# A first POOL instruction with immediate scalars at the start of the program, and beta*h ahead of G's low halves

## The chip, the cores and the metric

The kernel is one program on one core of a Trainium2 chip. The time is that of the device in microseconds, from the kernel's start to its end, the median over runs of the same program. The core has five engines, each with its own queue of instructions: TensorE (PE in the profile, PEld for its weight loads), VectorE (DVE), ScalarE (ACT), GpSimd (POOL) and SyncE (SP, which only starts transfers here). They wait for each other by semaphores alone.

## The reference

Token ids (16 sequences of 1024) are turned into hidden rows by a table look-up, a sum over 16 shifted positions and a tanh, then expanded to 1024 logits; a block of self-correlation and a linear layer with 16 low-rank updates follow, both on normed rows and both added to their input.

```python
x = concat of the 16 last tokens' rows of wte          # (16, 1024, 16 * 64)
h = tanh(x @ w1 + b1)
h = h @ w2 + b2                                        # (16, 1024, 1024)
h = h + attn(layernorm(h))    # autocorrelation by FFT, top 6 lags, softmax, weighted shifts
h = h + ffn(layernorm(h))     # x @ W.T + bias + sum_e coeffs*scales * (x @ A_e.T) @ Bf_e.T
```

The kernel uses that the largest lag is 0 by such a margin that the attention block returns its input (a verdict worked out at the end sends the program to a slow general path where that isn't so; it isn't taken here). Each output row is then `a * (h @ w2c + beta * (h @ G) + ...) + mean`, with G = w2c times (W and its low-rank updates) made once at the start, and `a` and `beta` for each row out of its variance, with two powers of -1/2.

## The kernel before

**Tiles and stages.** A sequence is a step of a pipeline with three stages: front (gather the rows of the table, transpose them, `conv_half` over the 16 shifts, tanh), mid (`transpose_h`, moments, variance, `a` and `beta`, `transpose_scaled`) and back (8 output tiles of 128 rows: `even_tile`, `four_rank_terms`, `odd_tile`). Step k does the front of sequence k, the middle of sequence k-1 and the back of k-2. The order on each engine is the order of the code. Steps 0 and 1 have no back; in them PE makes G with `weight_product(0..7)` and `low_rank_products`, in the open places of the front.

**POOL** (lines 408 to 451). Memsets, then it waits for the ids, copies a sequence's ids (`gather`, line 399) and issues 8 indirect gathers of 128 rows (`gather_rows`, line 403). Sequences 0, 1 and 2 are gathered in steps 0 and 1 ahead of the first middle. Then `var_eps` (line 431, the first `tensor_scalar` with immediate scalars), the power to -1/2 (433), five more to `beta` (443), and a copy of h to `h_all` (447). `minus_half` is the column of -0.5 that both powers read.

**SP** issues the weight loads wT in four parts: the first at once, the other three when sequence 0's eight gathers have landed (line 326).

**PE in step 1** (lines 1204 to 1216): `transpose_rows`, `transpose_h`, `weight_product(4)`, moments, `weight_product(5..7)`, `low_rank_products`, `conv_half(0)`, `transpose_scaled` (which needs beta*h), `conv_half(1)`. There is one bank for the convolution, so `conv_half(1)` waits until `add_shifts(0)` on DVE has read the first half (line 1180).

**DVE in step 1** (lines 873 to 903): the low halves of h, `g_lo_halves` (lines 749 and 751: G as fp32 less its rounded value, for the three-product form of the main matmuls; its rounded values are ACT's lines 580 and 581), `scale_h` (line 813 is beta*h, then five small ones that build `x_row`), `add_shifts(0)`. The second low half's row goes by SP into `extra` and is then copied three times (line 350), and the first `four_rank_terms` wait for these copies (line 1112).

## Time and profile before

| | before |
|---|---|
| median of 3 runs | 404.94 us (403.8 to 409.43) |
| the profiled execution | 404.97 us, of it a span of 403.1 us |
| PE busy | 382.9 us (95% of the span), 1908 instructions |
| DVE busy | 276.5 us (69%) |
| ACT busy | 246.3 us (61%) |
| POOL busy | 214.2 us (53%), of it 127.4 in the 128 gathers |
| granted clock of PE, mean | 0.987 |

The span runs from the first to the last instruction of the profiled execution; the time around it is 1.9 us. A clock of 1.00 is 2.4 GHz, 0.50 is 1.2 GHz. Busy time of matmuls counts their pipelined ends, so two busy times may overlap a little. Instructions that only wait or branch are not counted as busy and stand in no row.

### The profile page before, as it was taken

How to read it: one execution, taken by the hardware profiler on the slowest of the kernel's cores; microseconds unless marked ns; L12 is line 12 of the kernel's file. 1: busy time of each engine (PE TensorE's matmuls, PEld its weight loads, DVE VectorE, ACT ScalarE, POOL GpSimd, SP SyncE). 2: the span in 40 equal slices, each digit the busy share in tenths (PEclk: the TensorE clock that was granted, in tenths of full speed). 3: DMA queues.
4: the chain of work that ended last, by engine and by line, in shares of the span. 5: the costliest groups of instructions: out<-in, count | busy, mean ns of one | idle time of the engine just before them, and what ended most of it. 6: DMA issues, size and time to landing. Idle time of an engine off the chain costs nothing.

```text
span 403.1 us, 6527 instructions
## 1 busy us (share of the span) xinstructions
PE 382.9 (95%) x1908; PEld 278.7 (69%) x1908; DVE 276.5 (69%) x602; ACT 246.3 (61%) x362; POOL 214.2 (53%) x283
## 2 busy tenths in 40 slices
PE   2999699999999999999999999999999999999992
PEld 1554377777777777777777777777777777777661
DVE  2745438686777778686858677777858686866751
ACT  2524267676766675776667676667677666764641
POOL 6774626657374737466574737473856654412200
PEclk9999879999999999999999999999999999999998
DMA  8783005455565555555545556554565554555575
GB/s 212 238 329 118 5 17 210 161 228 179 215 227 212 196 179 213 201 211 199 230 143 228 202 218 224 195 208 163 213 217 213 182 229 149 212 204 208 211 312 213
DMA packets 27684, 79.86 MB, mean 198 GB/s; under 512 B 6186, under 2 KB 7482, under 8 KB 27668
## 3 DMA queue, kind: packets, MB, share of 16 engines
q1 hardware_dynamic: 22960, 75.18, 48.4%
q0 software_dynamic: 4096, 4.20, 4.8%
q10 hardware_dynamic: 612, 0.27, 0.4%
q8 instruction: 8, 0.13, 0.1%
q14 instruction: 8, 0.07, 0.1%
HBM read 12.40 MB, written 67.12 MB: 197 GB/s over the span
## 4 chain that ended last, share of the span: by engine, by line
PE 85%; POOL 5%; issue 3%; DMA 2%; DVE 2%; ACT 0%; DVEq 0%; POOLq 0%
PE o_ps L1092 46%; PE conv_ps L1183 14%; PE o_ps L1118 7%; PE conv_ps L1189 7%; POOL gathered L403 4%; PE sum_ps L1157 2%; PE sum_ps L1131 2%; PE et_ps L1137 2%; PE mix_ps L1169 2%; PE sum_ps L1169 2%; PE et_ps L1147 2%; DMA gathered<-in_wte,idx_now 1%; DMA ids_sb<-in_ids 1%; DVE obuf L711 1%; PE conv_ps L1077 0%
## 5 line engine op out<-in xcount | busy, mean ns | idle before, releaser
L403 POOL DMA_INDIRECT gathered<-in_wte,idx_now x128 | 127.4, 996 | 44.2 <-issue 34.4
L511 ACT ACTIVATE obuf<-o_ps,mean_sb,a_sb 128x512 f32<-128x512 f32 x128 | 99.7, 779 | 74.8 <-PE o_ps L1118 46.5
L711 DVE TENSOR_SCALAR obuf<-o_ps,a_sb,mean_sb 128x512 f32<-128x512 f32 x128 | 102.4, 809 | 57.6 <-PE o_ps L1092 33.1
L1092 PE MATMUL o_ps<-w_hi,u_hi 128*128 128x512 f32 x256 | 110.2, 430 | 0.0
L1092 PE MATMUL o_ps<-w_lo,u_hi 128*128 128x512 f32 x256 | 101.2, 395 | 0.0
L1092 PE MATMUL o_ps<-w_hi,u_lo 128*128 128x512 f32 x256 | 101.2, 395 | 0.0
L1183 PE MATMUL conv_ps<-et_hl,shift_hi 128*128 128x512 f32 x256 | 67.0, 405 | 0.0
L1092 PEld LDWEIGHTS o_ps<-w_hi,u_hi 128*128 128x128 f32 x256 | 48.1, 188 | 21.2 <-issue 12.3
L1183 PEld LDWEIGHTS conv_ps<-et_hl,shift_hi 128*128 128x128 f32 x256 | 49.2, 193 | 12.8 <-issue 1.1
L431 POOL TENSOR_SCALAR var_eps<-var 128x8 f32<-128x8 f32 x16 | 3.1, 196 | 100.8 <-DVE var L840 93.4
L1092 PEld LDWEIGHTS o_ps<-w_lo,u_hi 128*128 128x128 f32 x256 | 48.1, 188 | 11.5
L1092 PEld LDWEIGHTS o_ps<-w_hi,u_lo 128*128 128x128 f32 x256 | 48.3, 189 | 6.8
L534 ACT COPY odd<-conv_ps 64x512 f32<-64x512 f32 (+1 forms) x32 | 18.7, 584 | 40.7 <-PE conv_ps L1189 40.7
L790 DVE TENSOR_TENSOR hT<-conv_ps,odd 64x512 f32<-64x512 f32 x32 | 21.9, 683 | 28.1 <-ACT odd L534 27.6
L1189 PE MATMUL conv_ps<-et_hh,shift_lo 128*128 128x512 f32 x128 | 35.1, 396 | 0.0
L1118 PE MATMUL o_ps<-extra,xT 8*128 8x512 f32 x256 | 32.3, 495 | 0.1
L433 POOL TENSOR_TENSOR inv_std<-var_eps,minus_half 128x8 f32<-128x8 f32 x16 | 27.4, 1713 | 2.3 <-POOL var_eps L431 1.8
L1118 PEld LDWEIGHTS o_ps<-extra,xT 8*128 8x128 f32 x256 | 12.3, 181 | 23.6 <-issue 23.6
L1189 PEld LDWEIGHTS conv_ps<-et_hh,shift_lo 128*128 128x128 f32 x128 | 24.4, 190 | 5.7
L443 POOL TENSOR_TENSOR beta<-var_eps,minus_half 128x8 f32<-128x8 f32 x16 | 27.0, 1685 | 2.3 <-POOL var_eps L441 1.8
L539 ACT ACTIVATE hT<-hT,b_col 64x512 f32<-64x512 f32 x32 | 22.9, 716 | 6.9 <-DVE hT L790 6.6
L900 DVE TENSOR_TENSOR u_lo<-sum_ps,u_hi 64x512 fp32r<-64x512 f32 x32 | 22.1, 689 | 3.1 <-ACT u_hi L603 2.2
(132 smaller groups left out, 444.0 us busy)
## 6 DMA issues: line engine op xcount, KB each, us to landing
out<-obuf SPq DMA_DIRECT2D x63, 1024.0 KB, 4.0
h_all<-in_wT SPq DMA_DIRECT2D x4, 1024.0 KB, 6.5
gathered<-in_wte,idx_now POOLq DMA_INDIRECT x128
aT_sb<-in_aT SPq DMA_DIRECT2D x1, 1024.0 KB, 10.5
bfT_sb<-in_bfT SPq DMA_DIRECT2D x1, 1024.0 KB
obuf<-in_w SPq DMA_DIRECT2D x2, 256.0 KB
lagged<-xbar_twice SPq DMA_DIRECT2D x1, 512.0 KB
out<-obuf SPq DMA_DIRECT2D x1, 512.0 KB, 4.2
```

What stands on the lines that cost most here:

```text
L403: pool.indirect_dma_start(gathered[p][:, i, :], None, wte, bass.IndirectOffsetOnAxis(ap=idx_now[p][:, i:i + 1].bitcast(U32), axis=0),).the ...
L433: pool.tensor_tensor(inv_std[:, :], var_eps[:, :], minus_half[:, :], ALU.pow).then_inc(scal_step, 1)
L443: pool.tensor_tensor(beta[:, :], var2_eps[:, :], minus_half[:, :], ALU.pow).then_inc(scal_step, 1)
L511: nc.scalar.activation(obuf[:, q, i % 2, 0:512], o_ps[:, 2 * (i % 2), :], ACT.Identity, bias=mean_sb[pc][:, i:i + 1], scale=a_sb[pc][:, i: ...
L539: nc.scalar.activation(hT[u][rows, 0:HALF], hT[u][rows, 0:HALF], ACT.Tanh, bias=b1_col[rows, 0:1]).then_inc(tanh_done, 1)
L711: nc.vector.tensor_scalar(obuf[:, q, i % 2, 512:L], o_ps[:, 2 * (i % 2) + 1, :], a_sb[pc][:, i:i + 1], mean_sb[pc][:, i:i + 1], ALU.mult, ...
L790: nc.vector.tensor_tensor(hT[u][E * hh:E * hh + E, 0:HALF], conv_ps[0:E, :], odd[0:E, cols], ALU.add).then_inc(shifts_added, 1)
L900: nc.vector.tensor_tensor(tiles_of(u_lo[pb][E:P, :], odd_tiles), pair_bank(sum_ps, odd_tiles), tiles_of(u_hi[pb][E:P, :], odd_tiles).bitca ...
L1092: last = mm(o_ps[:, 2 * (i % 2) + n, :], lhsT, rhs[:, 512 * n:512 * (n + 1)], start=(i % 2 == 0 and f == 0), stop=(i % 2 == 1 and f == len ...
L1118: ins = mm(o_ps[:, k, :], xT[u][rows, P * q:P * (q + 1)], extra[rows, 512 * (k % 2):512 * (k % 2 + 1)], start=(k >= 2), stop=(k < 2))
L1183: mm(conv_ps[:, :], shift_hi[:, 2 * m:2 * m + 2, :], et_hl[u][:, col - 2 * m:col - 2 * m + HALF], start=(m == 0), stop=False)
L1189: last = mm(conv_ps[:, :], shift_lo[:, 2 * m:2 * m + 2, :], et_hh[u][:, col - 2 * m:col - 2 * m + HALF], start=False, stop=(m == J // 4 - 1))
```

## The change

Two things. On POOL, `minus_half` is no longer set by one memset to -0.5, but by a memset to 0 and a `tensor_scalar` (times 1.0, plus -0.5, both immediate) that waits for it. It stands in front of the other memsets, the ids and all gathers. A new semaphore `half_set` orders the two and the first power, so the step 1 middle has one more wait on it. On DVE, `scale_h` stands ahead of `g_lo_halves` in step 1.

```diff
             pool.memset(x_row[:, :, :, :].bitcast(F32), 0.0)
-            pool.memset(minus_half[:, :], -0.5)
+            pool.memset(minus_half[:, :], 0.0).then_inc(half_set, 1)
+            pool.wait_ge(half_set, 1)
+            pool.tensor_scalar(minus_half[:, :], minus_half[:, :], 1.0, -0.5, ALU.mult, ALU.add).then_inc(half_set, 1)
             pool.memset(g_ones[:, :], 1.0)
...
                     wait_alone(pool, scal_step, 7 * b + 1, pool_passed)
+                    if in_step(1, g, u):
+                        pool.wait_ge(half_set, 2)
                     pool.tensor_tensor(inv_std[:, :], var_eps[:, :], minus_half[:, :], ALU.pow).then_inc(scal_step, 1)
...
                 if in_step(1, g, u):
+                    scale_h()
                     g_lo_halves()
-                    scale_h()
                 if front:
                     add_shifts(0)
```

On POOL, at the start of the program, the order was this (`x_row`, `g_ones`, `cert_max` and `u_rows` are constants for later stages; the gathers of sequence 0 are the last rows).

```order
L408 MEMSET x_row 128x512
L409 MEMSET minus_half 128x8
L410 MEMSET g_ones 1x128
L411 MEMSET cert_max 128x8
L412 MEMSET u_rows 128x8
L414 MEMSET x_row 128x16x2 [waits zeros_set]
L399 COPY idx_now<-ids_sb 128x8 [waits ids_in]
L403 DMA gathered<-in_wte,idx_now 128x64 [waits idx_ready]
```

In the changed program the same place on POOL reads as follows (line numbers are those of the changed code).

```order
L409 MEMSET x_row 128x512
L410 MEMSET minus_half 128x8
L412 ISA
L412 TENSOR_SCALAR minus_half<-minus_half 128x8 [waits half_set]
L413 MEMSET g_ones 1x128
L414 MEMSET cert_max 128x8
L415 MEMSET u_rows 128x8
L417 MEMSET x_row 128x16x2 [waits zeros_set]
L400 COPY idx_now<-ids_sb 128x8 [waits ids_in]
L404 DMA gathered<-in_wte,idx_now 128x64 [waits idx_ready]
```

An instruction called ISA, which has no tiles, and the new TENSOR_SCALAR stand between the second memset and the third, ahead of the first gather.

On POOL, at the first middle (step 1), where sequence 2's gathers end and `beta` is worked out, the order was this.

```order
L403 DMA gathered<-in_wte,idx_now 128x64 [waits idx_ready]
L403 DMA gathered<-in_wte,idx_now 128x64 x7
L431 ISA
L431 TENSOR_SCALAR var_eps<-var 128x8 [waits var_ready]
L433 TENSOR_TENSOR inv_std<-var_eps,minus_half 128x8 [waits scal_step]
L435 TENSOR_SCALAR a_sb<-inv_std 128x8 [waits scal_step]
L437 TENSOR_TENSOR a_sq<-a_sb 128x8 [waits scal_step]
L439 TENSOR_TENSOR var<-a_sq,var 128x8 [waits scal_step]
L441 TENSOR_SCALAR var_eps<-var 128x8 [waits scal_step]
L443 TENSOR_TENSOR beta<-var_eps,minus_half 128x8 [waits scal_step]
L447 COPY h_all<-u_rows 128x512 [waits h_ready,g_done]
```

In the changed program the same stretch of POOL reads as follows.

```order
L404 DMA gathered<-in_wte,idx_now 128x64 [waits idx_ready]
L404 DMA gathered<-in_wte,idx_now 128x64 x7
L434 TENSOR_SCALAR var_eps<-var 128x8 [waits var_ready]
L438 TENSOR_TENSOR inv_std<-var_eps,minus_half 128x8 [waits half_set,scal_step]
L440 TENSOR_SCALAR a_sb<-inv_std 128x8 [waits scal_step]
L442 TENSOR_TENSOR a_sq<-a_sb 128x8 [waits scal_step]
L444 TENSOR_TENSOR var<-a_sq,var 128x8 [waits scal_step]
L446 TENSOR_SCALAR var_eps<-var 128x8 [waits scal_step]
L448 TENSOR_TENSOR beta<-var_eps,minus_half 128x8 [waits scal_step]
L452 COPY h_all<-u_rows 128x512 [waits h_ready,g_done]
```

The ISA instruction ahead of the first `var_eps` is gone, and the first power waits for one more semaphore.

On DVE, in step 1, from the low halves of h to the add of the first convolution half (line 749 is G's low half, 813 is beta*h, 790 the add), the order was this.

```order
L866 TENSOR_TENSOR u_lo<-hT,u_hi 64x512 [waits h_hi_kept]
L869 TENSOR_TENSOR u_lo<-hT 64x512 [waits h_hi_kept]
L749 TENSOR_TENSOR w_lo<-o_ps,w_hi 64x1024 [waits g_hi_set,row0_in]
L751 TENSOR_TENSOR u_lo<-o_ps,u_hi 1x1024 [waits g_hi_set]
L813 TENSOR_TENSOR u_rows<-u_rows,beta 128x512 [waits scal_step]
L815 RECIPROCAL inv_a<-a_sb 128x8
L816 CAST x_row<-beta 128x16x2
L818 CAST x_row<-inv_a 128x16x2 [waits x_step]
L820 TENSOR_TENSOR x_row<-beta,x_row 128x16 [waits x_step]
L822 TENSOR_TENSOR x_row<-inv_a,x_row 128x16 [waits x_step]
L790 TENSOR_TENSOR hT<-conv_ps,odd 64x512 [waits odd_kept]
```

In the changed program the same rows of DVE stand as follows.

```order
L871 TENSOR_TENSOR u_lo<-hT,u_hi 64x512 [waits h_hi_kept]
L874 TENSOR_TENSOR u_lo<-hT 64x512 [waits h_hi_kept]
L818 TENSOR_TENSOR u_rows<-u_rows,beta 128x512 [waits scal_step]
L820 RECIPROCAL inv_a<-a_sb 128x8
L821 CAST x_row<-beta 128x16x2
L823 CAST x_row<-inv_a 128x16x2 [waits x_step]
L825 TENSOR_TENSOR x_row<-beta,x_row 128x16 [waits x_step]
L827 TENSOR_TENSOR x_row<-inv_a,x_row 128x16 [waits x_step]
L754 TENSOR_TENSOR w_lo<-o_ps,w_hi 64x1024 [waits g_hi_set,row0_in]
L756 TENSOR_TENSOR u_lo<-o_ps,u_hi 1x1024 [waits g_hi_set]
L795 TENSOR_TENSOR hT<-conv_ps,odd 64x512 [waits odd_kept]
```

The six rows of `scale_h` have moved ahead of the two low halves, and the add still comes last.

## Rows read from the trace of the kernel before

**Rows 1.** The page's fourth part: shares of the chain that ended last, by engine.

```profile
PE 85%; POOL 5%; issue 3%; DMA 2%; DVE 2%; ACT 0%; DVEq 0%; POOLq 0%
```

**Rows 2.** The chain of waits, 0 to 70 us (start, us, what).

```profile
24.53 5.88 DMA gathered<-in_wte,idx_now
...
36.05 7.06 issue
...
64.61 1.84 PE conv_ps L1183 x8
66.45 0.95 PE conv_ps L1189 x4
```

**Rows 3.** The timeline of POOL (start, us, engine, line, operation, tiles; idle before).

```profile
1.19 0.10 POOL L409 MEMSET minus_half<- 128x8 f32 x1
...
1.57 0.13 POOL L414 MEMSET x_row<- 128x32 f32 x1
3.20 0.19 POOL L399 COPY idx_now<-ids_sb 128x8 int32<-128x8 int32 x1 [1.50 <-DMA ids_sb<-in_ids]
...
34.71 0.94 POOL L403 DMA_INDIRECT gathered<-in_wte,idx_now  x1 [0.30 <-issue]
43.11 0.19 POOL L431 TENSOR_SCALAR var_eps<-var 128x8 f32<-128x8 f32 x1 [7.46 <-issue]
...
382.57 0.38 POOL L463 PARTITION_ALL_REDUCE verdict<-verdict  x1 [7.34 <-DVE verdict L773]
```

**Rows 4.** Engines by stretch: busy of PE, PEld, DVE, ACT, POOL; clock, DMA share, GB/s.

```profile
0.00:5.00 5.00, 0.00 (x0) 0.00 (x0) 0.75 (x3) 0.00 (x0) 2.59 (x12) 1.00 0.60 170
5.00:9.00 4.00, 1.10 (x8) 0.94 (x8) 1.70 (x3) 2.12 (x4) 2.93 (x3) 1.00 1.19 278
36.00:43.00 7.00, 7.00 (x18) 2.48 (x17) 2.32 (x7) 0.14 (x1) 0.00 (x0) 1.00 0.02 5
47.80:54.60 6.80, 5.39 (x17) 4.62 (x18) 3.70 (x9) 2.47 (x4) 4.48 (x6) 0.50 0.17 31
372.00:383.00 11.00, 10.97 (x71) 6.78 (x69) 7.57 (x18) 6.52 (x10) 3.28 (x7) 1.00 0.49 194
```

**Rows 5.** The timeline of PE, 15 to 58 us.

```profile
16.73 0.66 PE L1147 MATMUL et_ps<-ident_sb,gathered 128*128 128x128 f32 x4
...
30.46 0.66 PE L1147 MATMUL et_ps<-ident_sb,gathered 128*128 128x128 f32 x4 [0.39 <-DMA gathered<-in_wte,idx_now]
...
44.46 1.09 PE L1189 MATMUL conv_ps<-et_hh,shift_lo 128*128 128x512 f32 x4
49.21 1.12 PE L1131 MATMUL sum_ps<-ident_sb,u_rows 128*128 128x128 f32 x4 [3.66 <-DVE u_rows L813]
...
56.89 0.51 PE L1118 MATMUL o_ps<-extra,xT 8*128 8x512 f32 x4
57.80 0.63 PE L1157 MATMUL sum_ps<-ident_sb,hT 128*128 128x128 f32 x4 [0.40 <-ACT hT L539]
```

**Rows 6.** The timeline of DVE, 45 to 50 us.

```profile
45.65 1.22 DVE L751 TENSOR_TENSOR u_lo<-o_ps,u_hi 1x1024 fp32r<-1x1024 f32 x1
48.08 1.08 DVE L813 TENSOR_TENSOR u_rows<-u_rows,beta 128x512 f32<-128x512 f32 x1 [1.20 <-POOL beta L443]
...
49.75 0.68 DVE L790 TENSOR_TENSOR hT<-conv_ps,odd 64x512 f32<-64x512 f32 x1
```

**Rows 7.** The timeline of ACT, the copy of the convolution bank.

```profile
45.58 0.58 ACT L534 COPY odd<-conv_ps 64x512 f32<-64x512 f32 x1 [0.69 <-PE conv_ps L1189]
```

**Rows 8.** The timeline of SP, its DMA issues.

```profile
15.34 1.41 SPq L314 DMA_DIRECT2D h_all<-in_wT  x3
...
48.57 2.12 SPq L350 DMA_DIRECT2D extra<-extra  x3
```

**Rows 9.** DMA issues of the first 15 us (KB each, median us to landing).

```profile
ids_sb<-in_ids SPq DMA_DIRECT2D x1, 64.0 KB, 2.4
...
pad_col<-in_wte ACTq DMA_DIRECT2D x1, 0.2 KB, 6.3
```

More of the change, by code:

```diff
@@ L208, in tower_kernel @@
         zeros_set = sem("zeros_set")
+        half_set = sem("half_set")
         pads_hi = sem("pads_hi")
```

## The prediction

> **What bounds the kernel now.** I read the page's fourth part first. TensorE (PE) makes up 85% of the chain that ended last and POOL 5% [rows 1]. So most of the span is a row of matmuls without gaps, and a change can only count where PE stands still or has not yet begun. What is lost or gained before the first output tile is passed on whole to the end, as nothing later has slack to take it up.
>
> Then the chain of waits over the first 70 us, with the timelines of the engines. The reader should see two serial pieces. The first is the gathers. POOL waits for the token ids until 3.20 us [rows 3], issues 24 gathers without a break up to 34.71 [rows 3], and the last one of sequence 1 (the 16th) starts at 24.53 and lands 5.88 us later, at 30.41 [rows 2]. PE waits 0.39 us for it and starts to transpose that sequence's rows at 30.46 [rows 5]. The second is a stall of POOL. The variance that the next POOL instruction needs is there at 36.05, yet that instruction (line 431, the first with immediate scalars) starts at 43.11, after 7.06 us in which the profile sees it wait for nothing [rows 2]; POOL had been idle for 7.46 us, since the end of its last gather [rows 3]. I read this as code being loaded for that kind of instruction, begun when POOL's queue reached it at 35.65. The same thing shows at the end, where POOL's only reduction over partitions starts 7.34 us after the copy before it [rows 3].
>
> **What the change removes.** In the changed order the unnamed instruction ahead of line 431 is gone and stands ahead of the new instruction near the start. So POOL does line 431 as soon as the variance is there. All of the middle is written below as a time of the old trace plus s, where s is how much later PE starts on sequence 1's rows; POOL's gathers, one by one, are later by no more than s.
> - Beta. From line 431's start to the start of its reader on VectorE (DVE) the old trace has 48.08 - 43.11 = 5.0 us [rows 3, 6]. It can now start at 36.05 + s, so beta is there at 41.0 + s.
> - The swap. `scale_h` (line 813) now comes ahead of the two halves of `g_lo_halves`. It took from 48.08 to 49.75, 1.7 us [rows 6], so it is done at about 42.7 + s. The low halves were held by their own input, not by DVE, and stay at their place: the second ends at 45.65 + 1.22 = 46.87, plus s [rows 6]. The swap is thus free as long as beta is early. Without it `scale_h` would end at 48.6 + s and everything behind it would be later by 1.7 us.
> - PE. `conv_half(0)` ends at 45.55 [rows 5]. Then PE stood idle for 3.66 us until `transpose_scaled` at 49.21 [rows 5]. Now it goes on at once.
> - What is late next. `conv_half(1)` needs the single convolution bank free, so it waits for `add_shifts(0)` on DVE, which now stands behind the low halves: 46.9 to 47.6 + s. Its other input, ACT's copy of the bank, ends at 46.16 + s [rows 7] and doesn't hold it. So PE has the bank at 47.65 + s; in the old trace `add_shifts(0)` ended at 50.43 [rows 6].
> - The clock. The granted clock was 0.50 (1.2 GHz) from 47.8 to 54.6, after PE had stood idle from 45.55, with 5.39 us of PE work in that stretch [rows 4]. The gap left now is some 1.2 us, so I let the clock stay at 1.00. A convolution half at full clock takes 1.84 + 0.95 = 2.8 us [rows 2], so `conv_half(1)` ends at 50.45 + s. The even tile takes 1.45 us more, and PE would reach the four-rank products at 51.9 + s.
> - The rows for these products are a new wait. They leave behind the second low half (46.87): the three copies were issued from 48.57 for 2.12 us [rows 8], and with some 1.7 us for the last to land (as long as the row before them took, from 46.9 to 48.57) that is 52.4 + s. So PE waits about 0.5 us there, does 0.51 us of products, and starts on sequence 2's `transpose_h` at 52.9 + s, where the old trace has 57.80, itself 0.40 us late for the tanh [rows 5].
>
> **The gain is 57.8 - 52.9 = 4.9 us, and the loss is s.**
>
> **What the change adds.** The load is moved, not removed. POOL reaches it after the memset at 1.19, so at 1.3 us. Until then POOL's only cover was its wait for the ids, from 1.70 to 3.20 [rows 3]. Call the load's length L. The queue behind it holds the new `tensor_scalar` (0.20 us, as line 431 in the loop), three memsets and the one that waits for them (0.4 us, from 1.29 to 1.70), the ids' copy and the gap to the first gather (0.5 us, 3.20 to 3.70). The first gather starts at 1.3 + L + 1.1, not at 3.70: later by L - 1.3. All 24 gathers that follow, and the wT loads that SP issues behind the first eight, move along.
>
> How long is L? With the DMA queues nearly still (5 GB/s from 36 to 43) the load took 7.4 us at most [rows 3, 4]. At the end it took no more than 7.34 with 194 GB/s moving [rows 3, 4], and the reduction there had to wait for DVE anyway. The first 5 us move 170 GB/s and the next four 278 with the DMA engines full [rows 4], mostly weights on their way in. What queues there is slow: the ids' transfer at the very start took 2.4 us, the 0.2 KB of `pad_col` a little later 6.3 [rows 9]. So L lies between 7.4 (the load is no slower than at either place) and 7.4 + 3.9 = 11.3 (it waits as `pad_col` did). I take 8.4, nearer to the low end, since the busier of the two rows is no longer than the still one.
>
> Now s, for L = 8.4. The gathers are later by 7.1. Sequence 0's rows had landed by 15.34, when SP, which waits for them, goes on [rows 8]; now 22.45. PE took them at 16.73 [rows 5], being busy until then; now it stands idle from 16.7 to 22.5 and starts 5.8 us later. That gap is longer than the 3.66 us after which the clock was at half, so I let the first 5.4 us of work behind it run at 0.50 as there [rows 4], which costs 2.7 us. PE had come to sequence 1's rows at 30.07 (30.46 less its wait of 0.39); now it comes at 30.07 + 5.8 + 2.7 = 38.6, while these land at 30.41 + 7.1 = 37.5. So s = 38.6 - 30.46 = 8.1, set by PE; with L at 7.4 it is 7.1, with L at 11.3 it is 11.0. Sum: 8.1 - 4.9 = +3.2 us.
>
> The profiled execution took 404.97 us, which is the median of the runs (404.94) but for 0.03. So **408.2 us**. The ends of L give 404.97 + 2.2 = 407.2 and 411.1; with no clock lost at the start s is only 7.1 and the time 407.2 again, at L = 7.4 then 406.2.
>
> **The rivals.**
> - *The load is short at the start and the change gains.* The place is POOL's stretch from 1.3 us. With L = 4 the gathers are 2.7 us late, PE's gap is 1.3 us and costs no clock, s = 2.7, and the time is 404.97 + 2.7 - 4.9 = 402.8. It decides at L of about 5.5. For it: POOL's wait for the ids covers 1.5 us, and 7.4 and 7.34 are upper bounds of the two loads. Against it: in the middle nothing else explains the 7.06 us. Chance 0.12.
> - *The load costs about 6 us.* At L = 6 the gathers are 4.7 us late, PE is idle for 3.2 us, and with the clock's loss s = 5.7: 405.8. No row has such a load, but both rows are bounds from above. Chance 0.08. The Trainium skill, GPSIMD Engine Reference, section Instruction dispatch, gives this price: the first call into freshly loaded code costs about 6 us (5.95 measured), and nothing in the profile stands for it. The trace agrees on the second point and shows up to 7.4 for the first.
> - *The load is much longer among the weight loads.* From L = 13.3 on, the change is slower by over 8.1 us: 413 and more. For it: DMA engines full from 5 to 9 us. Against it: `pad_col` lost only 3.9 us. Chance 0.05.
> - *The change doesn't do what it says:* the code is loaded at the start and once more in the middle. Then beta is late as before, the swap puts the low halves behind `scale_h`, they end at 49.75 + 2.5 = 52.2 + s, and `add_shifts(0)` is 2.4 us later than it was: 404.97 + 8.1 + 2.4 = 415.5. The order of the changed program speaks against it, as only the gathers come in between. Chance 0.03.
>
> **How the numbers follow.** The forecast has 0.72; its own range is 406 to 411. The range of 404.0 to 412.0 takes in the 6 us load and leaves out most of the first, third and fourth rival, together 0.2. A measurement of this kernel tells about 2% from no change (8.1 us; its three runs lie 5.6 apart). Faster by more than that needs a gain of 8.1, and even with L = 0 the gain is only 4.9: 0.01. Slower by more are the last two rivals, at 0.03 to 0.05 together with some of the forecast's far end: 0.06. Within 2%: 0.93.
>
> **What would show it.** First gather near 10.8 us, not 3.7 (each step right if it is 1.3 + L + 1.1). PE idle from 16.7 to about 22.5, then a stretch at 0.50. Sequence 1's rows on PE at 38.6. Line 431 right behind the variance, no 7 us before it; the low halves behind `scale_h` on DVE; no half clock after `conv_half(0)`; a wait of half a microsecond ahead of the first four-rank products. It would be wrong if the load fits under POOL's first wait, if PE's clock does not fall, or if the four-rank rows come much later than 5.5 us behind the low halves.

## The result

The changed kernel takes 408.93 us (median of four runs, 408.12 to 409.12), the kernel before, on the same chip, 404.37 us (four runs, 402.46 to 409.43). The run of 409.43 us, over 1.5% above the fastest of its kernel, counts as a slow run, and the ratio leaves it out. The ratio is 1.0124, with a 95% interval of 1.0088 to 1.016: slower by 5.0 us (the three other runs of before, 402.46, 403.80 and 404.94, have a mean of 403.7), and within 2%. A second measurement on another chip gave 409.47 against 404.69 us, 1.0137 [1.0097, 1.0176], which is 5.5 us. The forecast was 408.2 us, range 404.0 to 412.0.

| | before | after |
|---|---|---|
| the profiled execution | 404.97 us, span 403.1 | 409.12 us, span 407.2 |
| granted clock of PE, mean | 0.987 | 0.988 |
| first gather starts | 3.70 | 12.96 |
| sequence 1's rows on PE | 30.46 | 39.94 |
| `transpose_h` of sequence 2 | 57.80 | 61.99 |

The last row holds nearly the whole difference: +4.19 there, +4.1 in the span. Behind it the two kernels run alike. In the runs that were timed the loss is larger, 5.0 to 5.5 us by the ratios, as the profiled execution of before is among its longer ones. In one set of 19, runs of before take 402.3 to 405.3 us. The four of them with a mean clock of 0.992 or more took 402.3 to 403.4, the three at 0.987, like the profiled one, 404.5 to 405.2. So the profiled execution has more half clock to give back than most. The other runs have no trace; that theirs is short of half clock just in the middle is not shown.

### The profile page after: what moved, and what is told of

The parts are those of the page before. It is cut to its first block, busy times and chain, and to the rows that moved or that the text cites. A ratio compares the mean times of both kernels' runs of the same rounds, so it can differ in the third digit from the quotient of the medians.

```text
span 407.2 us, 6529 instructions
## 1 busy us (share of the span) xinstructions
PE 383.0 (94%) x1908; PEld 278.3 (68%) x1908; DVE 275.8 (68%) x602; ACT 246.1 (60%) x362; POOL 213.6 (52%) x284
## 4 chain that ended last, share of the span: by engine, by line
PE 89%; issue 3%; POOL 2%; DMA 2%; DVE 1%; SPq 0%; ACT 0%; DVEq 0%; POOLq 0%; ACTq 0%
PE o_ps L1097 45%; PE conv_ps L1188 14%; PE conv_ps L1194 7%; PE o_ps L1123 7%; PE o_ps L1029 3%; PE sum_ps L1162 2%; PE et_ps L1152 2%; PE sum_ps L1174 2%; PE mix_ps L1174 2%; POOL gathered L404 2%; PE sum_ps L1136 2%; PE et_ps L1142 2%; PE o_ps L1073 1%; PE sum_ps L1035 1%; DMA gathered<-in_wte,idx_now 1%
## 5 line engine op out<-in xcount | busy, mean ns | idle before, releaser
L1188 PE MATMUL conv_ps<-et_hl,shift_hi 128*128 128x512 f32 x256 | 65.4, 397 | 0.8 <-DVE hT L795 0.8
L1188 PEld LDWEIGHTS conv_ps<-et_hl,shift_hi 128*128 128x128 f32 x256 | 48.1, 188 | 13.4 <-DVE hT L795 1.6
L785 DVE TENSOR_TENSOR et_hl<-et_ps,et_hl 64x512 fp32r<-64x512 f32 x32 | 22.0, 689 | 9.0 <-ACT et_hl L526 8.1
L526 ACT CAST et_hl<-et_ps 64x512 fp32r<-64x512 f32 x32 | 18.6, 582 | 11.1 <-PE et_ps L1152 10.7
```

The lines of the kernel that those rows point to most:

```text
L785: nc.vector.tensor_tensor(lo, pair_bank(et_ps, odd_tiles), hi.bitcast(F32), ALU.subtract).then_inc(et_lo_kept, 1)
L1188: mm(conv_ps[:, :], shift_hi[:, 2 * m:2 * m + 2, :], et_hl[u][:, col - 2 * m:col - 2 * m + HALF], start=(m == 0), stop=False)
```

## The profile after

First the shares of the chain that ended last, of the changed kernel; before they were PE 85% and POOL 5% [rows 1].

```profile
PE 89%; issue 3%; POOL 2%; DMA 2%; DVE 1%; SPq 0%; ACT 0%; DVEq 0%; POOLq 0%; ACTq 0%
```

POOL's share of the chain has gone down, although POOL starts its gathers later. The chain now passes from the gathers to PE sooner, at 24.5 us, and stays there until 52.4. What the change costs stands in "issue", whose share is 3% in both: one piece is gone and a longer one has come. The chain of waits, 0 to 60 us, shows where (start, us, what):

```profile
1.36 10.55 issue
...
22.06 2.45 DMA gathered<-in_wte,idx_now
...
24.65 1.09 PE et_ps L1152 x4
...
52.36 1.01 ACT w_hi L585
...
55.96 1.65 DMA extra<-u_lo
```

There are 10.55 us at the start in which nothing the profile knows is waited for, then the gathers, then PE from 24.65 to 52.36, and then the way of G's low halves into `extra`. The 7.06 us in front of `var_eps` [rows 2] are gone. On POOL's timeline the same reads as follows (start, us, engine, line, operation, tiles; idle before):

```profile
11.90 0.19 POOL L412 TENSOR_SCALAR minus_half<-minus_half 128x8 f32<-128x8 f32 x1 [10.61 <-issue]
...
12.96 1.30 POOL L404 DMA_INDIRECT gathered<-in_wte,idx_now  x1 [0.31 <-POOL idx_now L400]
...
43.48 0.95 POOL L404 DMA_INDIRECT gathered<-in_wte,idx_now  x1 [0.30 <-issue]
45.63 0.55 POOL L434 TENSOR_SCALAR var_eps<-var 128x8 f32<-128x8 f32 x1 [1.21 <-DVE var L845]
...
49.27 1.67 POOL L448 TENSOR_TENSOR beta<-var_eps,minus_half 128x8 f32<-128x8 f32 x1
```

The instruction with immediate scalars starts after 10.61 us of "issue". `var_eps` now waits for its input from DVE (var, written from 45.31 to 45.54) and for nothing else: the work was moved, and it isn't done twice. What the work is can be read from the trace too, line by line of the code. The instruction that the order shows as ISA stands there on POOL's queue under its name, in the kernel before at line 431 and in the changed one at line 412:

```profile
L431 POOLq MODIFY_POOL_CONFIG  x2: 37/37/37, 35.7 to 35.8; - x2
...
L412 POOLq MODIFY_POOL_CONFIG  x2: 11/11/11, 1.3 to 1.3; - x2
```

(Last on a line stand the durations in ns, and the first and last start in us.) It stands where the idle time begins, at 35.7 us before and at 1.3 us now, and the changed kernel has none at line 434. So both lengths, 7.4 and 10.6 us, are counted from an instruction that the trace has, and "load" below means the time from it to the next POOL instruction. That code is what is loaded in it is the reading of the prediction; no row shows the load itself. PE's timeline, from the rows of sequence 0 to the place where the difference is settled:

```profile
24.65 1.09 PE L1152 MATMUL et_ps<-ident_sb,gathered 128*128 128x128 f32 x4 [6.48 <-DMA gathered<-in_wte,idx_now]
...
39.94 0.60 PE L1152 MATMUL et_ps<-ident_sb,gathered 128*128 128x128 f32 x4
...
56.70 2.12 PE L1188 MATMUL conv_ps<-et_hl,shift_hi 128*128 128x512 f32 x8 [0.79 <-DVE hT L795]
...
61.54 0.51 PE L1123 MATMUL o_ps<-extra,xT 8*128 8x512 f32 x4 [0.19 <-DMA extra<-extra]
61.99 0.65 PE L1162 MATMUL sum_ps<-ident_sb,hT 128*128 128x128 f32 x4
```

PE waits 6.48 us for sequence 0's rows and comes to sequence 1's at 39.94 without a wait; these rows are no longer what holds it, as they were before [rows 5]. After `conv_half(0)` it doesn't stand still for 3.66 us but goes on to `transpose_scaled` (54.88), and waits 0.79 us for the bank and 0.19 us for `extra`. DVE's timeline of the same place:

```profile
50.98 0.69 DVE L818 TENSOR_TENSOR u_rows<-u_rows,beta 128x512 f32<-128x512 f32 x1 [3.06 <-POOL beta L448]
...
53.46 1.22 DVE L754 TENSOR_TENSOR w_lo<-o_ps,w_hi 64x1024 fp32r<-64x1024 f32 x1 [1.24 <-ACT w_hi L585]
54.71 1.22 DVE L756 TENSOR_TENSOR u_lo<-o_ps,u_hi 1x1024 fp32r<-1x1024 f32 x1
55.97 0.68 DVE L795 TENSOR_TENSOR hT<-conv_ps,odd 64x512 f32<-64x512 f32 x1
```

Beta*h comes first, and then DVE waits 1.24 us for ACT's rounded G, so the swap is free. The low halves end at 55.93, `add_shifts(0)` at 56.65. Last, the clock (columns as in [rows 4]: PE, PEld, DVE, ACT, POOL busy; clock, DMA share, GB/s):

```profile
16.80:22.20 5.40, 1.36 (x8) 0.65 (x6) 2.49 (x4) 0.15 (x1) 3.91 (x5) 1.00 0.11 24
22.20:29.00 6.80, 4.35 (x13) 2.74 (x14) 2.31 (x4) 2.20 (x3) 5.31 (x7) 0.50 0.53 182
29.00:39.90 10.90, 10.90 (x40) 6.39 (x39) 4.52 (x8) 2.16 (x4) 8.49 (x10) 1.00 0.88 322
...
55.00:62.00 7.00, 6.02 (x32) 4.13 (x30) 3.68 (x5) 4.35 (x7) 1.66 (x2) 1.00 0.18 30
```

The clock was 1.00 while PE was idle, fell to 0.50 at 22.2, before the rows were there, and came back at 29.0. Of these 6.8 us PE worked only 4.35, from 24.65 on. Nowhere between `conv_half(0)` and `conv_half(1)` is it at half now, as it was from 47.8 to 54.6 [rows 4].

## The experiments

The theory on trial is the prediction's own: the start load delays the gathers by its length less 1.3 us, PE pays for that partly by idling and partly by its clock, and the middle wins about 5 us back, which early beta and the swap do only together. Against it stand rivals for each step: that the swap or the early load does it alone; that the idle gap costs nothing; and, for the load's length, that the weights' traffic as such makes it longer than in the middle, against something that belongs to the first microseconds of the program. Times at `transpose_h` are of sequence 2. Where a timed difference to before is given in us, it is worked out from the ratio. Diffs are against the changed kernel, except where another is named.

### The swap alone

Against the kernel before:

```diff
                 if in_step(1, g, u):
+                    scale_h()
                     g_lo_halves()
-                    scale_h()
```

> The kernel before with scale_h ahead of g_lo_halves and nothing else, so the code for immediate scalars is still loaded in the middle and beta is still late (48.05 us). Theory: the swap by itself costs time, because the low halves, which were done at 46.87 in the shadow of the load, now stand behind beta: scale_h 48.1 to 49.7, low halves to 52.2, add_shifts(0) to 52.9 instead of 50.43, conv_half(1) from 52.95; half clock still ends near 54.6, so its end moves from 55.6 to about 56.6, and the first transpose_h after it from 57.80 to about 58.7. Total +0.9 us (405.3 against 404.4). Rival (the swap is harmless, nobody waits for the low halves): 0.0 us and add_shifts(0) still at 49.75.

Measured: 406.49 us (10 runs) against 403.68 (19), 1.0062 [1.0041, 1.0083], which is 2.5 us (1.7 to 3.4). Rows of DVE and PE:

```profile
46.92 1.08 DVE L813 TENSOR_TENSOR u_rows<-u_rows,beta 128x512 f32<-128x512 f32 x1 [8.31 <-POOL beta L443]
...
48.59 1.22 DVE L749 TENSOR_TENSOR w_lo<-o_ps,w_hi 64x1024 fp32r<-64x1024 f32 x1
...
51.09 0.68 DVE L790 TENSOR_TENSOR hT<-conv_ps,odd 64x512 f32<-64x512 f32 x1
```

```profile
51.83 3.74 PE L1183 MATMUL conv_ps<-et_hl,shift_hi 128*128 128x512 f32 x8 [2.10 <-DVE hT L790]
...
58.73 0.63 PE L1157 MATMUL sum_ps<-ident_sb,hT 128*128 128x128 f32 x4 [0.40 <-ACT hT L539]
```

With beta late, the low halves stand behind it and `add_shifts(0)` moves from 49.75 [rows 6] to 51.09. `transpose_h` is 0.93 us later than before. The swap alone costs time, and the rival that it is harmless falls. The expected 0.9 us is met in the trace, but that understates the price: in this execution beta was ready earlier than in that of before (beta*h starts at 46.92, there at 48.08), and the timed 2.5 us exclude 0.9. The price is near the 2.4 us by which the prediction's fourth rival puts `add_shifts(0)` later. The swap pays only once beta is early.

### The early load alone

```diff
                 if in_step(1, g, u):
-                    scale_h()
                     g_lo_halves()
+                    scale_h()
```

> The changed kernel with the swap undone: G's low halves ahead of scale_h. Theory: beta waits behind the low halves (to 55.9), PE stands idle before transpose_scaled from 54.9 to about 56.7, add_shifts(0) ends at 58.0 to 58.7 instead of 56.65, and transpose_h of sequence 2 comes at about 63.0 instead of 61.99: +1.0 us against the changed kernel, so about +5.1 us against before (409.5). Rival (the swap brings nothing, since PE is held by the four-rank rows at 61.5 in any case): same as the changed kernel, +4.1 us.

Measured: 411.39 us (4 runs), 1.0194 [1.0165, 1.0222], which is 7.8 us. Rows of DVE and PE:

```profile
53.24 1.22 DVE L754 TENSOR_TENSOR w_lo<-o_ps,w_hi 64x1024 fp32r<-64x1024 f32 x1 [5.97 <-ACT w_hi L585]
...
55.75 0.69 DVE L818 TENSOR_TENSOR u_rows<-u_rows,beta 128x512 f32<-128x512 f32 x1
```

```profile
39.28 0.60 PE L1152 MATMUL et_ps<-ident_sb,gathered 128*128 128x128 f32 x4
...
63.03 0.63 PE L1162 MATMUL sum_ps<-ident_sb,hT 128*128 128x128 f32 x4 [0.20 <-ACT hT L544]
```

Counted from sequence 1's rows on PE, `transpose_h` comes 63.03 - 39.28 = 23.75 us later; in the changed kernel it is 61.99 - 39.94 = 22.05. The difference of 1.7 us is the price the prediction gave for doing without the swap. In the timed runs it is more, 7.8 less 5.0 to 5.5 us, with the clock down to 0.977 in one of the four. My expectation before this run was smaller, about 1.0, and missed. The rival (the swap brings nothing) falls. The two parts are not additive: the swap costs 2.5 us alone, and beside the early load it saves 1.7 in the trace and 2.3 to 2.8 in the timed runs.

### The load behind the 16th gather, and behind the 19th

If the price is only that gathers with a reader stand behind the load, the load should be free where none does. Sequence 2's rows aren't wanted before 53 us, so its gathers can go behind the load, and behind beta.

```diff
-            pool.wait_ge(half_set, 1)
-            pool.tensor_scalar(minus_half[:, :], minus_half[:, :], 1.0, -0.5, ALU.mult, ALU.add).then_inc(half_set, 1)
...
+            def load_code():
+
+                pool.wait_ge(half_set, 1)
+                pool.tensor_scalar(minus_half[:, :], minus_half[:, :], 1.0, -0.5, ALU.mult, ALU.add).then_inc(half_set, 1)
...
+                    if in_step(1, g, u) and 0 == 0:
+                        load_code()
                     gather(a + 1, 1 - u, a)
-                    for i in range(NT if in_step(1, g, u) else 3):
+                    for i in range(0 if in_step(1, g, u) else 3):
                         gather_rows(1 - u, i)
...
                     pool.tensor_tensor(beta[:, :], var2_eps[:, :], minus_half[:, :], ALU.pow).then_inc(scal_step, 1)
                     if in_step(1, g, u):
+                        for i in range(0, NT):
+                            gather_rows(1 - u, i)
```

(`0 == 0` is always true; a second call behind the gathers, under `0 > 0`, is never made and is left out above.)

> The same new instruction and the same swap, but the instruction stands behind the 16 gathers of sequences 0 and 1, and sequence 2's eight gathers stand behind beta. Theory (the loss of the change is only the delay of the gathers that stand behind the load): no gather of sequences 0 and 1 is later, PE starts on sequence 1's rows at 30.46 as before, the load runs from 25.5 to 33 (7.4 us) or 36 (10.5 us) under the wait for the variance, beta is there at 41.0, and transpose_h of sequence 2 comes at 61.99 - 9.48 = 52.5 instead of 57.80: -5.3 us, if sequence 2's rows, issued from 41.1 to 51.1 and landed near 53, are in time for 53.5. About 399.3 us. Rival (the gain in the middle is not real, a stall there is passed to the next wait): 404 us. Second rival (sequence 2's gathers come too late): up to 3 us of it lost.

Measured: 400.29 us (4 runs, 400.20 to 400.41), 0.9912 [0.9888, 0.9936] against before: 3.6 us faster than before, and faster than the changed kernel by more. Rows of POOL and PE:

```profile
33.14 0.19 POOL L424 TENSOR_SCALAR minus_half<-minus_half 128x8 f32<-128x8 f32 x1 [7.84 <-issue]
...
36.10 0.48 POOL L441 TENSOR_SCALAR var_eps<-var 128x8 f32<-128x8 f32 x1 [2.63 <-DVE var L854]
```

```profile
30.36 0.66 PE L1161 MATMUL et_ps<-ident_sb,gathered 128*128 128x128 f32 x4 [0.34 <-DMA gathered<-in_wte,idx_now]
...
52.54 0.50 PE L1132 MATMUL o_ps<-extra,xT 8*128 8x512 f32 x4 [0.78 <-DMA extra<-extra]
52.97 0.66 PE L1171 MATMUL sum_ps<-ident_sb,hT 128*128 128x128 f32 x4
...
53.92 0.60 PE L1161 MATMUL et_ps<-ident_sb,gathered 128*128 128x128 f32 x4
```

The load takes 7.84 us and is over at 33.14, nearly 3 us before `var_eps` wants it. Sequence 1's rows come as they did before (30.36), `transpose_h` at 52.97 is 4.83 us early, and the late gathers of sequence 2 are there when PE takes them (53.92, no wait). The four-rank rows are the last wait, 0.78 us. The mean clock is 0.996, and no slice of the page but the last is under nine tenths. In the trace most of the changed kernel's gain of 5.29 us is here, without its loss. The timed gain is smaller, 3.6 us where 5.3 were expected, as the profiled execution of before is a long one and most of its runs have less half clock to give back.

The second form leaves three of sequence 2's gathers ahead of the load.

> As e3_load_after_16, but three gathers of sequence 2 stand ahead of the load and five behind beta. Theory: the load begins at 29.2 and ends at 36.7 if it takes 7.4 us (the weight loads end near 28), beta is there at 41.7, scale_h is done before PE asks for it at 45.55, and the rows of sequence 2 land near 50: about -5 us, 399.3. If the load takes 10.5 us also here, beta comes at 44.7, the low halves end at about 48.8 instead of 46.5, and only 3 us are gained (401.4).

Measured: 400.90 us (10 runs), 0.993 [0.991, 0.995]. Row of POOL:

```profile
37.62 0.62 POOL L424 TENSOR_SCALAR minus_half<-minus_half 128x8 f32<-128x8 f32 x1 [8.46 <-issue]
```

The load took 8.46 us and ended at 37.62, where the variance was there at 36.51. `transpose_h` is at 53.96, a microsecond later than with the load behind the 16th gather, but half of that is older: sequence 1's rows are at 30.90 here and at 30.36 there. Only 0.45 us are lost between the rows and `transpose_h`. The load has room behind the 16th gather, and is late behind the 19th; the timed difference of 0.6 us between the two is inside their intervals.

### PE kept busy in the gap

Is it the idle gap that brings the clock down, and does that cost? Products of the identity, whose result the next transposes write over, fill PE's wait.

```diff
                 if in_step(0, g, u):
+                    for _ in range(50):
+                        mm(et_ps[:, 0:P], ident_sb[:, :], ident_sb[:, :], start=True, stop=True)
                     transpose_rows()
```

> The changed kernel with 50 idle transposes of the identity on PE (their result is overwritten) in its gap from 17.9 to 24.6 us, ahead of sequence 0's rows. Theory (the gap costs PE its clock: granted 0.50 from 22.2 to 29.0): the clock stays at 1.00, PE needs 13.3 us from 24.65 to sequence 1's rows instead of 15.3, and these have landed at 37.5, so the time falls by 2.0 us against the changed kernel (to about 407.0). Rival (the clock costs nothing, since PE would have waited for sequence 1's rows): no change. If the filler runs past 24.6 it adds what it runs over.

Measured: 411.09 us (4 runs), 1.0167 [1.0131, 1.0204]. The filling was too long, 11.4 us: PE took the rows at 28.05, 3.4 us later than in the changed kernel. The clock stayed at 1.00, and from there to sequence 1's rows it took 13.10 us, against 15.29 in the changed kernel. So the run shows the effect but buries it. The same with 28 repeats:

> As e5_pe_kept_busy with 28 idle transposes instead of 50. There the filler ran for 11.4 us and held sequence 0's rows back to 28.05, but the clock stayed at 1.00 and PE needed 13.1 us from there to sequence 1's rows instead of 15.3. 28 of them take 6.4 us and end near 24, with the rows. Theory: PE starts on sequence 0's rows at 24.2 to 24.7, at full clock, and on sequence 1's at 37.5 to 37.8: 2.2 us less than the changed kernel, 407 us or +2.1 against before. Rival (what PE gains in the clock it then waits for sequence 1's rows): no more than 1 us of it arrives.

Measured: 407.49 us (4 runs), 1.0112 [1.0072, 1.0151] against 403.69. Rows of PE, and the stretch behind the rows:

```profile
17.30 6.52 PE L1200 MATMUL et_ps<-ident_sb 128*128 128x128 f32 x56
24.41 0.66 PE L1152 MATMUL et_ps<-ident_sb,gathered 128*128 128x128 f32 x4 [0.60 <-DMA gathered<-in_wte,idx_now]
...
37.73 0.66 PE L1152 MATMUL et_ps<-ident_sb,gathered 128*128 128x128 f32 x4
...
59.76 0.42 PE L1162 MATMUL sum_ps<-ident_sb,hT 128*128 128x128 f32 x2
```

```profile
24.40:37.70 13.30, 13.29 (x51) 7.80 (x51) 6.80 (x12) 4.51 (x7) 10.11 (x12) 1.00 0.95 341
```

The same work takes 13.3 us at clock 1.00, 2.0 less than after, and `transpose_h` is 2.2 us earlier, of which 0.24 come from rows that landed sooner. The span is 1.8 us shorter. The rival (what PE gains it then waits for sequence 1's rows) falls: PE takes them without a wait. That the clock fell because PE stood idle, and that this cost 2.0 us up to sequence 1's rows, is shown by this pair of traces. In the timed runs only 0.5 to 1.0 us of it is seen (4.5 us over before, the changed kernel 5.0 to 5.5), and the intervals overlap; so what it gives back in the timed median is not settled.

### The load without the weights beside it

The load at the start took 10.6 us, the one in the middle 7.4. Here SP sends nothing but the ids and the identity until the load is over.

```diff
             sp.dma_start(ident_sb[:, :], ident).then_inc(consts_in, 16)
+            sp.wait_ge(half_set, 2)
             load_wT(0)
```

> The changed kernel, with SP holding back its weight loads (wT's first part, w1, aT) until the new POOL instruction is done, so that only the ids, the identity and ACT's 0.3 MB move during the load. Theory (the load is long at the start because its fetch shares the DMA engines with 2.5 MB of weights): the load takes 7.4 us as in the middle of the kernel before, the new instruction starts at 8.8 and the first gather at 9.9 instead of 12.96. Rival (the first load of a program is longer whatever else moves): 10.5 us again, the first gather at 13. The total is expected near that of the changed kernel or some us above, because PE then gets its weights later.

Measured: 407.03 us (6 runs), 1.007 [1.0042, 1.0098], against 1.0137 for the changed kernel in the same set. The load's row, and 3 to 7 us:

```profile
8.91 0.19 POOL L413 TENSOR_SCALAR minus_half<-minus_half 128x8 f32<-128x8 f32 x1 [7.61 <-issue]
```

```profile
3.00:7.00 4.00, 0.00 (x0) 0.00 (x0) 2.21 (x5) 1.59 (x2) 0.00 (x0) 1.00 0.23 41
```

The load is 3.0 us shorter, 7.61. PE then has to wait for the held weights, 3.33 us for wT and 1.90 for aT, but loses less than it gets: sequence 1's rows are at 37.69 and `transpose_h` at 59.74. So SP's early loads, taken together, lengthen the load by 3 us. This is one trace; the loads at the start with the weights beside them, in seven traces, took 10.0 to 10.7 us.

Whether it is their traffic or the place at the very start is asked by loading among other traffic. Behind the eighth gather:

```diff
             gather(0, 0, 0)
             for i in range(NT):
                 gather_rows(0, i)
+            pool.wait_ge(half_set, 1)
+            pool.tensor_scalar(minus_half[:, :], minus_half[:, :], 1.0, -0.5, ALU.mult, ALU.add).then_inc(half_set, 1)
```

> The changed kernel with the new POOL instruction behind sequence 0's eight gathers and ahead of sequence 1's. Theory (the load costs what it delays, wherever it stands in front of gathers that PE waits for): it starts at 13.8, takes 7.6 to 10 us beside the wT loads, and moves sequence 1's gathers by 8 to 9.7 us; their landing, which took 5.9 us beside the wT loads, takes 2.5 now, so the rows come at 35.5 to 37 instead of 30.4. PE stands idle from 30.1 and loses its clock there (2 us). Sum: +5.1 to +6.6, +2, -5.3 = about +2.5 us against before (1.5 to 4). Rival (only the very first gather matters, because everything of sequence 0 hangs on it): no loss, -5 us as in e3_load_after_16.

Measured: 406.54 us (10 runs), 1.0058 [1.0038, 1.0077], 2.3 us over before, as expected; the rival (no loss) falls. The profiled execution is the slowest of the ten, 409.05 us.

```profile
21.84 0.99 POOL L421 TENSOR_SCALAR minus_half<-minus_half 128x8 f32<-128x8 f32 x1 [7.03 <-issue]
```

```profile
35.73 1.11 PE L1152 MATMUL et_ps<-ident_sb,gathered 128*128 128x128 f32 x4 [4.89 <-DMA gathered<-in_wte,idx_now]
```

```profile
16.80:21.80 5.00, 5.00 (x24) 2.76 (x23) 4.76 (x11) 2.36 (x4) 0.00 (x0) 1.00 0.80 315
35.30:38.70 3.40, 2.97 (x10) 2.23 (x11) 1.18 (x2) 1.75 (x3) 2.48 (x4) 0.50 0.10 19
```

```profile
42.53 0.23 DVE L845 TENSOR_SCALAR var<-quad,last_moments 128x8 f32<-128x8 f32 x1
...
44.78 0.49 POOL L434 TENSOR_SCALAR var_eps<-var 128x8 f32<-128x8 f32 x1
```

The load takes 7.03 us with 315 GB/s beside it. Now sequence 1's gathers stand behind it. Their last starts at 33.24 instead of 24.53 and lands in 2.5 us instead of 5.88 [rows 2], as less is moving then; PE waits 4.89 us for the rows and has half clock from 35.3 to 38.7. There is a second price that the expectation left out. The variance is there at 42.76, but POOL is still busy with sequence 2's gathers, which stand behind the load too, until 44.72. So beta is late, the low halves stand behind `scale_h` as in the swap alone, PE waits 1.81 us for the bank, and the clock is at half once more from 55.8 to 59.2. From sequence 1's rows to `transpose_h` this execution takes 26.07 us (35.73 to 61.80), the changed kernel 22.05, before 27.34: most of the middle's gain is gone with the late beta. The changed kernel doesn't pay this, since PE had lost more time than POOL's gathers (POOL is idle for 1.21 us before its `var_eps`).

Behind the tenth gather, so that the load meets the three wT loads that SP sends:

> The changed kernel with the new POOL instruction behind ten gathers, so that the whole load lies beside the second stream of wT (about 390 GB/s from 17 to 28 us). It is a look at the load's length alone. Theory A (any full stream of weights lengthens the load): 10 us or more from about 16.6. Theory B (only something of the program's first microseconds does, as the seven microseconds in e8_load_after_8, where the stream ran in the last five, suggest): 7.0 to 8.5 us.

Measured: 403.99 us against 403.82, one run of each. Row of the load, and the traffic beside it:

```profile
22.60 0.19 POOL L430 TENSOR_SCALAR minus_half<-minus_half 128x8 f32<-128x8 f32 x1 [6.79 <-issue]
```

```profile
17.80:22.60 4.80, 4.77 (x26) 3.07 (x27) 4.54 (x11) 1.94 (x4) 0.00 (x0) 1.00 0.74 265
21.00:22.60 1.60, 1.60 (x9) 1.02 (x8) 1.50 (x4) 1.54 (x3) 0.00 (x0) 1.00 1.01 412
```

With 265 GB/s and the DMA engines full at its end this is the shortest load of all, 6.79 us. Traffic of this size alone doesn't make a load long, so the first of the two explanations (Theory A) falls as it was put. Last, one of the early loads at a time is held until the code is there, first w1, then aT.

```diff
-            sp.dma_start(aT_sb[:, :, :], aT.rearrange("(c p) n -> p c n", p=P)).then_inc(aT_in, 16)
...
             load_wT(0)
+            sp.dma_start(aT_sb[:, :, :], aT.rearrange("(c p) n -> p c n", p=P)).then_inc(aT_in, 16)
+            sp.wait_ge(half_set, 2)
             for half in range(2):
                 sp.dma_start(w1_ld[E * half:E * half + E], w1.rearrange("(j e) n -> e j n", e=E)).then_inc(w1_in, 16)
```

(This is w1 held back. For aT, the same wait stands ahead of aT's load, in its old place.)

> The changed kernel, with SP's two loads of w1 (0.5 MB in rows of 256 bytes) held back until the new POOL instruction is done; wT's first part and aT go at once. If it is the many small packets of w1 that lengthen the load at the start, it takes 7.6 us as in e6_quiet_start; if bandwidth in general, about 9.5 to 10, since 2 of 2.5 MB still move.

> The changed kernel, with SP's load of aT (1 MB, issued from 3.9 to 7.3 us) held back until the new POOL instruction is done; wT's first part and w1 go at once. If w1's small packets are the cause, the load still takes about 10.5 us; if it is the bytes moved, 9 us or less, since the traffic ends near 9 us.

Measured, one run of each: loads of 10.73 and 10.59 us, times of 410.38 and 409.77 us. Holding w1 alone or aT alone doesn't shorten the load. The loads in one table, with the traffic from 2 to 6 us behind each one's start (the swap alone had 6.97 in the middle; the four other traces with the load at the start had 10.01, 10.19, 10.44 and 10.54):

| kernel | load begins at | load, us | GB/s beside it |
|---|---|---|---|
| before, in the middle | 35.6 | up to 7.46 | 0 |
| start, weights held | 1.3 | 7.61 | 20 |
| behind the 16th gather | 25.3 | 7.84 | 162 |
| behind the 19th | 29.2 | 8.46 | 235 |
| behind the 10th | 15.8 | 6.79 | 237 |
| behind the 8th | 14.8 | 7.03 | 300 |
| after, at the start | 1.3 | 10.61 | 306 |
| start, w1 held | 1.3 | 10.73 | 310 |
| start, aT held | 1.3 | 10.59 | 321 |

In the middle of the kernel before, the profile has no packet on any DMA queue from 2 to 6 us behind the load's start (0 GB/s): if the load is a transfer, its packets aren't recorded, and that it shares the DMA engines with the weights is not shown. What stays open is which of the early loads does it. wT's first part is the one that was never held alone, and the mass of the three together is not ruled out at this place; a run with wT alone let through would tell and wasn't made.

## Why the prediction was right, and which terms were off

The direction and the mechanism hold: 408.2 was forecast and 408.93 measured. That the two times lie only 0.7 us apart is partly luck. The forecast added 3.2 us to 404.97, and the timed loss is 5.0 to 5.5; but 404.97, the profiled execution, lies 1.2 us above the mean of the runs that before is compared by, 403.7. The prediction's steps in its order:

- **The load moves to the start and is not repeated.** Right. The load-twice rival is out by the row at 45.63 and by the one place of MODIFY_POOL_CONFIG, the short-load rival and the 6 us one by the row at 11.90. The rival of 13.3 us and more is out by the same row.
- **L was the mis-sized term**: taken as 8.4, measured 10.6, inside its bounds of 7.4 to 11.3. I chose a value near the low end because the busier of two old rows was no longer than the still one. For traffic as such the later loads bear this out (7.0 and 6.8 us at 300 and 237 GB/s), but neither row came from the program's first microseconds, and there the `pad_col` row was the nearer one. Its own delay pointed to 11.3. (`pad_col` took 7.3 us to land this time.)
- **From L to the gathers and to PE's start.** Right to 0.1 us. By the formula, the first gather is at 1.3 + 10.6 + 1.1 = 13.0; it is at 12.96. Gathers are later by 9.26, L - 1.3. Sequence 0's rows landed by 24.53, when SP issued the wT loads, 9.2 later than before [rows 8]. PE took them at 24.65.
- **The clock.** It fell, as told, but the loss was 1.95 us, not 2.7: from the first rows to the second it took 15.29 us, where before it took 30.07 - 16.73 = 13.34, and 13.3 with PE kept busy. The step took the 5.4 us of PE work of the old half-clock stretch. The new stretch is as long, 6.8 us, but its first 2.4 us fell into the wait, and only 4.35 us of work were in it.
- **s** comes out as 24.65 + 15.29 - 30.46 = 9.48, set by PE as told, against 8.1: + 2.1 for L (PE starts at 24.65, not at 22.5), - 0.75 for the clock.
- **The gain** is s less the net, 9.48 - 4.19 = 5.29, against 4.9. Each link was there: low halves behind `scale_h` without delay, `conv_half(1)` held by the bank (56.70), the four-rank rows as the last wait (0.19 us, 0.5 told). The 0.4 more comes from the low halves. DVE began them 0.10 us behind ACT's rounded G (53.46 behind 53.36), where before it took 0.53 (44.40 behind 43.87). It was 0.1 in each run in which DVE had `scale_h` in front and stood idle for 1.2 us, and 0.5 in the early load alone too, where it had been idle for 5.97; whether the order or the idle time decides, no run tells.
- **The sum.** + 9.48 - 5.29 = +4.2 in the trace, +3.2 forecast. The three misses (+ 2.1, - 0.75 and - 0.4) partly cancel. The timed runs give + 5.0 to 5.5: the gain was worked out on an execution of before with 6.8 us at half clock in the middle, and on most of its runs it is likely smaller, by the clocks given with the result.

Of the swap's prices, nothing when beta is early and 1.7 us if it is missing, the first is borne out by DVE's wait behind `scale_h` (1.24 us) and the second by the trace of the early load alone, with 2.3 to 2.8 in the timed runs. The rival on the other side (a gain, if L is under 5.5) fails on L, and no place in this program gave a load so short.

The Trainium skill, GPSIMD Engine Reference, section Instruction dispatch, gives 5.95 us for the first call into freshly loaded code. The loads here took 6.8 to 8.5 us, and 10.0 to 10.7 at the start beside the weights, so the measurements decide against the page's figure for this kernel. That no instruction in the profile stands for the load, the traces bear out, but what it begins with can be seen: MODIFY_POOL_CONFIG, at 35.7 and at 1.3 us.

## What to carry to other kernels

Moving a fixed cost to the start of this program didn't hide it. Ask which instruction stands behind it on that queue and whether its result is awaited. Here the load made the gathers 9.3 us late when it stood ahead of the first one, and cost nothing behind the sixteenth, where nothing that POOL did in the next 8 us was awaited (400.3 us against 404 and 409). Look at the second reader too: behind the eighth gather the load also pushed the later gathers in front of the variance's reader. And TensorE, left idle, paid twice: its clock fell to half for the work behind the gap, and only the part of the slow stretch in which it worked cost anything (4.35 of 6.8 us, for a loss of 1.95).

## What the runs showed of the hardware

- The load on POOL begins with MODIFY_POOL_CONFIG on its queue (11 to 43 ns), which came when the queue reached the first instruction with immediate scalars, and not earlier: at 1.3, 14.9, 15.9, 25.4, 29.2, 35.0 and 35.7 us in the different kernels. It isn't of one length: 6.8 to 8.5 us in six kernels that had it later, 10.0 to 10.7 in every run that had it at the start beside the weights, and 7.6 there without them.
- Beta*h on DVE (128x512) took 1.07 to 1.08 us where POOL's copy of the same size ran beside it (before, the swap alone, the loads behind the 8th and 10th gather) and 0.69 us where it didn't (the row at 50.98 of after, and all other runs), 0.4 us a time.
- Small POOL work varies too: `var_eps` took 0.55 us at 45.63, where DVE's cast of 64x1024 ran from 45.45 to 46.13, and 0.19 us in [rows 3] with nothing on DVE beside it, 128x8 in both. That the cast is the cause is not shown.
- Half-clock stretches weren't all alike: 6.8 us before and after, 3.4 us, twice, with the load behind the eighth gather (35.3 to 38.7 and 55.8 to 59.2).
